# Second graph layer: a second tile of every fifth group picked by one-hot products, and ScalarE makes each picked tile's last one-hot chunk

**Trace summary.** The page is one execution under the profiler, slowest core; times in us unless marked ns, Lnnn a source line. Parts: engine busy times, 40 slices in busy tenths (PEclk is TensorE's granted clock), DMA queues, the critical chain, the costliest instruction groups (busy, mean ns, idle before and its releaser), DMA issues.

```text
span 1677.2 us, 28114 instructions
## 1 busy us (share of the span) xinstructions
PE 1314.4 (78%) x8020; PEld 777.2 (46%) x8020; DVE 1331.4 (79%) x2700; ACT 683.2 (41%) x1723; POOL 1208.4 (72%) x1276
## 2 busy tenths in 40 slices
PE   4277788887898998653888888888888888787886
PEld 2123233322233332332666656666666666565665
DVE  7668788877799999544999887888878877888784
ACT  3467778877722222344333223332323322333221
POOL 3377777777777777774777777777777777777774
PEclk9677799989999999755999998999999999999999
DMA  3333333333333333332332233222333223333231
GB/s 111 73 74 74 73 78 76 77 73 77 73 78 77 79 78 79 78 75 50 83 81 75 74 82 83 76 74 73 83 82 78 73 73 79 86 77 74 74 79 46
DMA packets 144215, 128.17 MB, mean 76 GB/s; under 512 B 54323, under 2 KB 122675, under 8 KB 144052
## 3 DMA queue, kind: packets, MB, share of 16 engines
q0 software_dynamic: 40192, 86.90, 21.9%
q1 hardware_dynamic: 103428, 39.31, 9.0%
q10 hardware_dynamic: 432, 0.07, 0.0%
HBM read 120.92 MB, written 5.22 MB: 75 GB/s over the span
## 4 chain that ended last, share of the span: by engine, by line
POOL 48%; issue 17%; DVE 4%; PE 2%; DMA 1%; DVEq 0%; ACT 0%; POOLq 0%; SPq 0%
POOL work L675 40%; POOL work L666 9%; DVE big L1173 2%; PE ps L1654 1%; DVE work L1130 1%; DMA work<-table,src_i 0%; PE ps L1791 0%; DVEq L1137 0%; PE ps L1613 0%; DVE keep L1119 0%; DVE big L1144 0%; DVE ps L1127 0%; PE ps L1602 0%; DMA out<-work 0%; PE ps L1620 0%
## 5 line engine op out<-in xcount | busy, mean ns | idle before, releaser
L675 POOL DMA_INDIRECT work<-table,src_i x706 | 669.9, 949 | 232.7 <-issue 215.0
L666 POOL DMA_INDIRECT work<-table,src_i x550 | 523.6, 952 | 212.7 <-issue 166.3
L1778 PE MATMUL ps<-keep,work 128*128 128x384 bf16 x2525 | 461.0, 330 | 47.9 <-DVE work L1404 47.8
L1778 PEld LDWEIGHTS ps<-keep,work 128*128 128x128 bf16 x2525 | 246.6, 102 | 205.8 <-DVE work L1404 67.9
L1654 PE MATMUL ps<-big 128*17 128x512 f32 x800 | 292.3, 619 | 32.1 <-DVE big L1173 32.0
L1791 PE MATMUL ps<-work 128*128 128x128 f32 x1616 | 223.5, 297 | 99.1 <-DMA work<-table,src_i 95.4
L1173 DVE SCALAR_TENSOR_TENSOR big<-ps,big 128x512 f32<-128x512 f32 x400 | 270.8, 741 | 0.1
L1791 PEld LDWEIGHTS ps<-work 128*128 128x128 f32 x1616 | 210.8, 209 | 124.1 <-issue 100.3
L1404 DVE TENSOR_TENSOR work<-selfs,ps 128x640 bf16<-128x640 int16 x250 | 197.9, 815 | 17.9 <-PE ps L1778 17.4
L1425 DVE TENSOR_TENSOR big<-big,ps 128x128 f32 x404 | 116.2, 288 | 113.6 <-PE ps L1791 73.1
L1404 DVE TENSOR_TENSOR work<-zl,ps 128x640 bf16<-128x640 int16 x255 | 199.0, 814 | 4.3 <-PE ps L1778 3.6
(11 more groups left out here) (189 smaller groups left out, 1367.0 us busy)
## 6 DMA issues: line engine op xcount, KB each, us to landing
work<-table,src_i POOLq DMA_INDIRECT x1256
typ_f<-typ_r SPq DMA_DIRECT2D x202, 64.0 KB
dstb<-dst_r SPq DMA_DIRECT2D x138, 64.0 KB
w_sb<-vtab SPq DMA_DIRECT2D x552, 1.0 KB
dstb<-src_r SPq DMA_DIRECT2D x101, 64.0 KB
table<-big SPq DMA_DIRECT2D x5, 360.0 KB, 3.8
out<-work SPq DMA_DIRECT2D x25, 64.0 KB
table<-keep SPq DMA_DIRECT2D x23, 64.0 KB
```

Source lines behind the costliest of these rows:

```text
L666: nc.gpsimd.indirect_dma_start(out=g0[:, gi % SL, t, :], out_offset=None, in_=table0, in_offset=bass.IndirectOffsetOnAxis(ap=src_i[:, tile ...
L675: nc.gpsimd.indirect_dma_start(out=g1[:, s, t, :], out_offset=None, in_=table1, in_offset=bass.IndirectOffsetOnAxis(ap=src_i[:, gi * G + t ...
L1778: last = mm(cols((6 + s % 2) * 512, 3 * D), ohx[:, c % OHS, j, :], split[:, b].rearrange("p k c -> p (k c)"), start=(b == 0), stop=(b == N ...
```

**Timings so far.**

- median of 3 runs: 1680.53 us (1680.49 to 1683.48)
- profiled execution: 1678.9 us, span 1677.2 us
- busy over the span: PE 78%, DVE 79%, ACT 41%, POOL 72%
- stretch 1200 to 1300 us of the second layer: PE 82.51, DVE 81.89, ACT 29.46, POOL 75.62 us busy, granted clock 0.97
- coefficients of one group on PE (L1766, four matmuls): 0.53 us
- output blocks stored: 25, of them 23 inside the loop over the groups

**Task.**

```python
# N, E, D, R, B = 3125 nodes, 103125 edges (sorted by dst), 128 features, 32 relations, 8 bases
def layer2(h, src, dst, etype, norm, weight, w_comp, loop_weight, h_bias):
    W_rel = jnp.einsum('rb,bdf->rdf', w_comp, weight)
    seg = etype * n_nodes + dst
    agg = jax.ops.segment_sum(h[src] * norm, seg, num_segments=n_rels * n_nodes)
    agg = agg.reshape(n_rels, n_nodes, d_in)
    node_repr = jnp.einsum('rnd,rdf->nf', agg, W_rel) + h_bias + h @ loop_weight
    return jax.nn.relu(node_repr)

h = jnp.maximum(_layernorm(x), 0.0);  x = x + gat_layer(h, src, dst, ...)       # first layer
h = jnp.maximum(_layernorm(x), 0.0);  x = x + layer2(h, src, dst, etype, norm, ...)
```

**Change tried.** In 20 of the 101 groups (those whose number leaves 2 when divided by 5) a second tile, number 6, is picked by products too, and GpSimd gathers six tiles instead of seven. The picks are numbered through by `q`. VectorE makes four chunks of each pick instead of five. ScalarE makes the fifth from the source row itself, with five Squares and one Relu over the whole chunk, once the chunk that had the buffer before has been used. The load of a source row now waits, besides what it waited for, until ScalarE has made the last chunk of the pick that had the same one of the two row buffers. On ScalarE the source differences of the following pick now stand ahead of the types of the next group, and the last chunk behind them. On SyncE the types of a group are now loaded ahead of its source rows. The second pick of a group stands last in the turn on TensorE and VectorE.

```diff
...
 CB = 5
 NC = NB // CB
 CW = CB * P
+NV = NC - 1
 HF = C + 1
 ROWF = H * HF
 ROW0 = ROWF + H
...
 PICK = G - 1
 OHS = 3
+EVERY = 5
+def picked_tiles(gi):
+    return (PICK, PICK - 1) if gi % EVERY == 2 and gi + 1 < NG else (PICK,)
+def gathered_tiles(gi):
+    return G_LAST if gi + 1 == NG else G - len(picked_tiles(gi))
+PICKS = [(gi, t) for gi in range(NG) for t in picked_tiles(gi)]
+BEHIND = [sum(1 for g, t in PICKS if g <= gi) for gi in range(NG)]
+def picks_of(gi):
+    return [q for q, (g, t) in enumerate(PICKS) if g == gi] if gi < NG else []
 XT = 256
 CG = XT // S0
...
         s_bp = sem("s_bp")
         s_low = sem("s_low")
         s_xo = sem("s_xo")
+        s_xq = sem("s_xq")
+        s_xa = sem("s_xa")
         s_xm = sem("s_xm")
         s_xg = sem("s_xg")
         s_fp = sem("s_fp")
...
         def exists(gi):
             return gi < NG
-        def gathered(gi, nth):
-            return nth * (16 * PICK) if exists(gi + 1) else nth * (16 * PICK) - 16 * (PICK - G_LAST)
+        def gathered(gi):
+            return sum(16 * gathered_tiles(g) for g in range(gi % SL, gi + 1, SL))
         def gathered0(gi):
             return (gi // SL + 1) * 16 * G - (16 * (G - S_LAST) if gi == NS - 1 else 0)
...
                 sp.wait_ge(s_out, n * 16 + 16)
                 sp.sem_inc(s_ofree, 1)
-            def sources(gi, s):
-                if gi > 1:
-                    sp.wait_ge(s_srch, gi - 1)
-                sp.dma_start(srcb[:, s % 2, :], src_r[at(gi * G + PICK, 1), :].to_broadcast([P, P])).then_inc(got_r[s % 2], 16)
+            def sources(q):
+                gi, t = PICKS[q]
+                if q > 1:
+                    sp.wait_ge(s_srch, q - 1)
+                    sp.wait_ge(s_xa, q - 1)
+                sp.dma_start(srcb[:, q % 2, :], src_r[gi * G + t:gi * G + t + 1, :].to_broadcast([P, P])
+                             ).then_inc(got_r[q % 2], 16)
+            def types(gi):
                 if gi > 1:
                     sp.wait_ge(s_oeT, gi - 1)
                 for k in range(2):
                     tile = gi * G + k * 4
-                    sp.dma_start(typb[:, s % 2, k, :], typ_r[tile:tile + 4, :].unsqueeze(1).to_broadcast([4, R, P])
-                                 ).then_inc(got_t[s % 2], 16)
+                    sp.dma_start(typb[:, gi % 2, k, :], typ_r[tile:tile + 4, :].unsqueeze(1).to_broadcast([4, R, P])
+                                 ).then_inc(got_t[gi % 2], 16)
             def relational(gi, s, nth):
                 if exists(gi + 2):
-                    sources(gi + 2, s)
+                    types(gi + 2)
+                for q in picks_of(gi + 2):
+                    if q > 1:
+                        sources(q)
             def block_part(k, n):
                 if k == SL:
...
             sp.sem_inc(s_ofree, 1)
             with sp.If(general < 1):
                 sp.wait_ge(s_ohT, NS)
-                sources(0, 0)
-                sources(1, 1)
+                for k in range(2):
+                    sources(k)
+                    types(k)
                 groups(relational, block_part)
                 for n in LATE:
                     store(n)
...
             def gathers1(gi, s, nth):
                 if gi >= SL:
                     pool.wait_ge(s_agg1, gi - SL + 1)
-                for t in range(PICK if exists(gi + 1) else G_LAST):
+                for t in range(gathered_tiles(gi)):
                     nc.gpsimd.indirect_dma_start(
                         out=g1[:, s, t, :], out_offset=None, in_=table1,
                         in_offset=bass.IndirectOffsetOnAxis(ap=src_i[:, gi * G + t:gi * G + t + 1], axis=0),
...
                 nc.scalar.copy(split[:, c * CB:c * CB + CB, 1, :],
                                left[i % 2].rearrange("p (b c) -> p b c", b=CB)).then_inc(s_mid, 1)
-            def sources(gi, s, arrived):
-                act.wait_ge(got_r[s % 2], arrived * 16)
-                if gi > 1:
-                    act.wait_ge(s_xo, gi * NC - NC)
-                for c in range(NC):
-                    last = nc.scalar.activation(srcx[s % 2][:, c, :], srcb[:, s % 2, :], ACT.Identity, scale=-1.0,
+            def sources(q):
+                act.wait_ge(got_r[q % 2], 16 * (q // 2 + 1))
+                if q > 1:
+                    act.wait_ge(s_xo, (q - 1) * NV)
+                for c in range(NV):
+                    last = nc.scalar.activation(srcx[q % 2][:, c, :], srcb[:, q % 2, :], ACT.Identity, scale=-1.0,
                                                 bias=node_f[:, c * CB:c * CB + 1])
                 last.then_inc(s_srch, 1)
+            def last_chunk_of(q):
+                act.wait_ge(s_xm, q * NC + NC - OHS)
+                mine = ohx[:, (NC - 1) % OHS]
+                for j in range(CB):
+                    last = nc.scalar.activation(mine[:, j, :], srcb[:, q % 2, :], ACT.Square, scale=-1.0,
+                                                bias=node_f[:, NV * CB + j:NV * CB + j + 1])
+                last.then_inc(s_xq, 1)
+                act.wait_ge(s_xq, q + 1)
+                nc.scalar.activation(mine, mine, ACT.Relu, scale=-1.0, bias=1.0).then_inc(s_xa, 1)
             def types1(gi):
                 act.wait_ge(got_t[gi % 2], 32 * (gi // 2 + 1))
...
                 nc.scalar.activation(ohT[:], ohT[:], ACT.Relu, scale=-1.0, bias=1.0).then_inc(s_oeT, 1)
             def relational(gi, s, nth):
-                if exists(gi + 1):
-                    types1(gi + 1)
-                if exists(gi + 2):
-                    sources(gi + 2, s, nth * 2 + s // 2)
+                for k, q in enumerate(picks_of(gi + 1)):
+                    if q + 1 < len(PICKS):
+                        sources(q + 1)
+                    if k == 0:
+                        types1(gi + 1)
+                    last_chunk_of(q)
             with act.If(general < 1):
                 root(IN_LOOP + NC + 1, slice(0, 2))
...
                 split_middle(3)
                 act.wait_ge(s_left, 7)
                 split_middle(4)
-                sources(0, 0, 1)
-                sources(1, 1, 1)
+                sources(0)
+                sources(1)
                 types1(0)
+                last_chunk_of(0)
                 groups(relational)
         @block.vector
...
                     in1=bank(5, G * B).rearrange("p (t b) -> p t b", t=G).unsqueeze(3).to_broadcast([P, G, B, W1]),
                     op=ALU.mult).then_inc(s_sel, 1)
-            def picks(gi, s, chunks):
+            def picks(q, chunks):
                 for c in chunks:
                     if c == 0:
-                        dve.wait_ge(s_srch, gi + 1)
+                        dve.wait_ge(s_srch, q + 1)
                     if c >= OHS:
-                        dve.wait_ge(s_xm, gi * NC + c - OHS + 1)
-                    elif gi and c < NC - OHS:
-                        dve.wait_ge(s_xm, gi * NC - NC + c + OHS + 1)
+                        dve.wait_ge(s_xm, q * NC + c - OHS + 1)
+                    elif q and c < NC - OHS:
+                        dve.wait_ge(s_xm, q * NC - NC + c + OHS + 1)
                     nc.vector.tensor_tensor(out=ohx[:, c % OHS],
-                                            in0=srcx[s % 2][:, c, :].unsqueeze(1).to_broadcast([P, CB, P]),
+                                            in0=srcx[q % 2][:, c, :].unsqueeze(1).to_broadcast([P, CB, P]),
                                             in1=block_p, op=ALU.is_equal).then_inc(s_xo, 1)
-            def picked(gi, s):
-                dve.wait_ge(s_xm, gi * NC + NC)
-                nc.vector.tensor_reduce(out=g1[:, s, PICK, :],
-                                        in_=bank(6 + s % 2, 3 * D).rearrange("p (k c) -> p c k", k=3), axis=AX.X,
+            def picked(q):
+                gi, t = PICKS[q]
+                dve.wait_ge(s_xm, q * NC + NC)
+                nc.vector.tensor_reduce(out=g1[:, gi % SL, t, :],
+                                        in_=bank(6 + q % 2, 3 * D).rearrange("p (k c) -> p c k", k=3), axis=AX.X,
                                         op=ALU.add).then_inc(s_xg, 1)
             def window1(gi, k):
...
             n1 = [[]]
             def relational(gi, s, nth):
-                after = (s + 1) % SL
-                if exists(gi + 1):
-                    picks(gi + 1, after, range(1))
+                of = picks_of(gi + 1)
+                if of:
+                    picks(of[0], range(1))
                     places1(gi + 1)
-                    picks(gi + 1, after, range(1, OHS))
+                    picks(of[0], range(1, OHS))
                 if gi:
                     n1[0].append(window1(gi - 1, 3))
                     add1(gi - 1, (s - 1) % SL, n1[0])
                 n1[0] = []
-                if exists(gi + 1):
-                    picks(gi + 1, after, range(OHS, NC))
+                if of:
+                    picks(of[0], range(OHS, NV))
                     n1[0].append(window1(gi, 0))
                     select1(gi + 1, 1 - s % 2)
```

(37 more changed lines are left out.)

**Outcome.** Change in run time: +20.2%.

With the change the kernel takes 2021.01 us (median of 4 runs, 2015.34 to 2027.96) against 1680.51 us before: 1.2023 times the time, 95% interval 1.2000 to 1.2047. It is 340.5 us slower.

What follows compares the result with a forecast made beforehand. GpSimd's gathers were taken to bound before, a ring through the row buffers after: ring turns, second picks and stores sum to 1251 us against 876, 375 more, giving 2055 us, taken as 2040; 8 in 10 between 1920 and 2130.

Steps and rivals of the forecast that it cites:

- Which engine bounds: Second layer before the change: GpSimd bounds, its seven gathers taking about 8.8 us a group, TensorE and VectorE little over 80% busy.
- The ring: Row's load, differences, types, coefficients, chunk 1, Squares and Relu follow one another; a buffer frees only after ScalarE's last chunk.
- Its size: From one last chunk to the next, the ring's links were put at 9.8 us a group, more than GpSimd's 8.8.
- the differences: ScalarE's turning of the freshly loaded source row into differences, within the ring: 1.6 us.
- The load: Source row in the ring, from issue to use: 3.1 us.
- The second picks: Turns of a group's second pick have no types in their ring: about 7.2 us each, 20 of them.
- The stores: Each of 23 stores in the loop stands ahead of a row's load on SyncE: 5.5 us more each.
- The base: Time before the change that the new turns' sum was set against: 876 us.
- The sum for after: Turns with the change: 100 x 9.8 + 20 x 7.2 + 23 x 5.5 = 1251 us.
- What remains beside the ring: 20 gathers go, 25 us; VectorE's load stays about the same: 101 chunks fewer, 80 more, 20 more sums.

**Why the prediction was right.**

The forecast was 2040 us, in a range of 1920 to 2130 us; the kernel took 2021.0 us against 1680.5 before. The main cause of the loss is the order of ScalarE's instructions together with two row buffers that are held longer: with ScalarE doing the types and the last chunk ahead of the next pick's source differences, and nothing else altered, the kernel took 1747.8 us, 273 us less than with the change; and without second picks that same reordering took it from 1900.8 to 1679.1 us, the time of the kernel before.

- **Which engine bounds.** It was said that GpSimd's seven gathers, 8.8 us a group, bound the second layer before, so that any ring longer than that would show in full. Right: before, 215.0 of the 232.7 us that GpSimd idled between these gathers were issue and no wait; after the change it idles 364.9 us for TensorE's group products, and every turn but those of second picks takes 9.0 us or more (the very last excepted).
- **The ring.** It was said that the row's load, its differences, the types, the coefficients, chunk 1, the Squares and the Relu stand one behind the other. Right, link for link: the changed kernel's timeline shows them touching each other, 9.21 us from 1281.33 to 1290.54. With four row buffers instead of two, and the order kept, most turns fell to 6.8 to 7.7 us and the kernel to 1889.0 us.
- **Its size.** The sum was 9.8 us a turn, and the undisturbed turn takes 9.1 to 9.2. The term that was mis-sized is the differences: five were counted, and the change makes four, 1.19 us from the start of the differences (1285.09) to that of the types (1286.28) instead of 1.6. The load was put at 3.1 us and took 2.95. Against this, the ordinary turns' mean is 9.50 us, as most of those behind a second pick take 10.3 to 10.8: in one of 10.44 us TensorE waits there for VectorE and for the types (1.47 and 1.92 us), and the 20 products after that took 5.95 us where 20 take 3.41 at full clock. The fall of the granted clock (0.88 from 1200 to 1600 us, 0.97 before) was not in the forecast.
- **The second picks.** Predicted 7.2 us each, measured 6.8 to 7.5.
- **The stores.** Predicted were 23 turns with 5.5 us more, 126 us; measured were 18 turns with 6.4 us more (15.87 - 9.50), 115 us. That SyncE would stay with the store and ask for the next row some 5 us late was right (5.1 us). That it would do so in each of 23 turns was wrong: 18 turns are long. Four stores were issued in turns directly ahead of a second pick, behind the row's issue and not ahead of it, and those turns took 9.2 to 9.5 us; one came behind the last pick. With the second picks taken out and all else as in the change, 22 turns are long. And 20 of such a turn's products run at the lower clock, which was not foreseen: of the 6.3 us that one long turn took more, 5.0 are the row's late issue and 1.2 the slower coefficients and chunk 1.
- **The base.** 876 us for the 100 turns before was too much: it is 100 times the seven gathers, but the first turns take 7.4 us, as gathered tiles lie ready, and the whole is 850.9 us. (The seven were put at 8.8 us beside 1.28 us each, which would be 9.0; they start 1.25 us apart, so 8.8 stands.) The sum for after was 1251 us, and 1200.9 were measured. Both errors are on the same side and half cancel, which is luck: 375 us more were summed, and 350 measured in the turns; the ends of the two kernels differ by some 8 us the other way (after the last Relu of the last chunk 19.4 us, after the last Relu of types before 32.6 us, and the first comes 5.5 us later).
- **What remains beside the ring.** The forecast let the 25 us of saved gathers and the added products vanish in the ring. Alone, the second picks with all chunks on VectorE took 1717.4 us, 38.9 us more than before, not 25 less: from 1200 to 1600 us TensorE waited 58.9 us for VectorE's chunks, against 15.3 before. With ScalarE's chunk and its order turned it is 1747.8 us, 30 us more again, though that chunk costs nothing where nothing is picked twice (1679.1 us). A likely reading is that its chain of five Squares and a Relu, 2.3 us, shows only where TensorE has little slack: in those 400 us TensorE waits 14.5 us for its Relu. But it waits 11.7 us for it in the kernel of 1679.1 us too, and no run took these 30 us apart.

Two of the prices can be read beside a page. The Trainium skill, "ScalarE: Activation LUTs", section "What ACT_TABLE_LOAD costs", gives 280 ns + 0.833 ns a column for an ACTIVATE whose bias is a pointer, and 186 ns + 0.833 for one with immediates. By that a Square over 128 columns takes 387 ns and the Relu over 640 takes 719; the profile after has 388 and 736, so the trace agrees to within 3%. The Trainium skill, "DMA: Bandwidth & Descriptors", section "Rules for kernel authors", advises to issue a DMA early and to wait on its semaphore late, so that the fixed cost overlaps. The runs agree: where the load of 64 KB is issued late and waited for at once, its 3 us stand in every ordinary turn (154 us of ScalarE's waits from 1200 to 1600 us); where other work stands between, ScalarE waits 7.7 us for it in the same stretch.

**What to carry to other kernels.**

When a buffer gets one more reader, follow what waits for its release, all the way round: if the engine that frees it must, in its own order, first consume the next load into it, the DMA's latency becomes part of every turn. Add the ring's links from rows of the trace and hold the sum against the turn of the engine that bounds now; here 9.8 against 8.8 us was enough to see the loss, and moving the consumer of the load to the end of the turn takes the load out of it. Look also at what the DMA-issuing engine waits for between two loads (here a store), and count the slack of the engines that take over work before giving it to them: here some 1.4 us a group (8.8 - 7.4, an estimate) did not hold a second pick in every fifth.

**What the runs showed of the hardware that was not expected.**

- A row's load of 64 KB, broadcast to 128 partitions, takes some 3 us from the start of the issue to the first instruction that uses it: 3.06 us in the kernel before (1245.68 to 1248.74), and in the changed kernel 2.95 us as the median of the waits for it, mostly between 2.8 and 3.7 us.
- TensorE's granted clock follows its waits within one turn: in these kernels 20 products of 384 columns took 3.41 us at 2.4 GHz, but 6.13 us at 1.2 GHz after a wait of 6.47 us, and 5.95 us after two waits of 1.47 and 1.92 us a few microseconds apart. A wait is thus paid more than once. From 1200 to 1600 us the granted clock was 0.97 before, 0.88 with the change, 0.91 with four row buffers, and 0.99 with ScalarE's order turned, with TensorE busy 329, 300, 312 and 337 of the 400 us.
